# State-space stage: the decays multiplied into C and B, both parts of y summed in one pair of PSUM banks, the gate products between the convolutions, and the high spreads on ScalarE

## The chip, the cores and the metric

The kernel runs on one core of a Trainium2 chip. The metric is the time of one execution in microseconds (us), as the median of several runs. Its instructions go to TensorE (PE, whose weight loads the profile keeps apart as PEld), VectorE (DVE), ScalarE (ACT), GpSimd (POOL) and SyncE (SP, which issues the DMAs).

## The reference, cut to what matters

The program is attention, a feed-forward stage, a state-space stage and a second feed-forward stage on 2048 tokens of 512 channels, each behind a layer norm and with a residual. The change is in the state-space stage only. Its input width of 512 becomes 1024 gate channels, 1024 x channels, 16 of B, 16 of C and 16 step sizes dt; there are 16 heads of 64 channels.

```python
xBC = jax.nn.silu(causal_conv_of_4(xBC))
dt = jax.nn.softplus(dt + dt_bias)
A = -jnp.exp(A_log)
dA = jnp.exp(dt * A)
def step(h, inp):
    x_t, B_t, C_t, dt_t, dA_t = inp
    h = h * dA_t[:, :, None, None] + (dt_t[:, :, None] * x_t)[..., None] * B_t[:, None, None, :]
    y = jnp.einsum('bhpn,bn->bhp', h, C_t)
    return (h, y)
y = ys + D_skip[None, None, :, None] * x
y = y * jax.nn.silu(gate)
var = jnp.mean(y * y, axis=-1, keepdims=True)
y = y * jax.lax.rsqrt(var + EPS) * norm_w
return jnp.einsum('bld,do->blo', y, W_out)
```

The recurrence is computed by chunks of 128 tokens. In a chunk y has two parts: one from the tokens of the chunk (C times B, times the decay between two tokens, times dt·x), and one from the state that the chunk starts with (C times the state, times the decay since the chunk's start). The state then decays over the chunk and takes up B times dt·x, each token times its decay to the chunk's end.

## The kernel before

`build_qkv`, `build_attention`, `build_ffn`, `build_ssm` and `build_ffn` run one after the other. `build_ssm` goes over 4 blocks of 512 tokens, each of J = 4 chunks. The order of the work on every engine is written out by hand, in one function for each step, and semaphores tie the engines together; every engine's queue is taken in order. A product of two fp32 operands is three matmuls (high by high, low by high, high by low). PSUM holds two `proj` banks that rotate by the list `order`, two `seg` banks, `inside` (two banks) and `across` (two banks).

On PE a block runs:

- Nine **convolutions** (`convolved`, L1903, 12 matmuls each; number 0 makes B, C and dt, 1 to 8 make x). ACT copies each from PSUM (`fill`), DVE convolves it (L1704 to L1713), ACT takes the silu (L1560), PE turns it to rows of tokens (`rows`, L1917), ACT stores it (`store_tok`, L1575, L1580).
- Eight **gate halves** (`gate_half`, L1927, 12 matmuls each), two for each chunk. In the block's first part stand (0,0), (0,1) and (1,0); the five others stand between the chunks' own steps.
- Sixteen **segments** (`segment`, L1981, 2 matmuls each, four heads in each): the sums of log decays between pairs of tokens. Each needs a high and a low spread, made by POOL (L1493); DVE makes the high ones of chunk 0 (L1768). ACT turns the sums to decays (L1634), with DVE's product by C·B behind it (L1801).
- `decays` (L1966): three small products; ACT makes the decays from the chunk's start, to its end, and over it (L1641, L1647).
- For each chunk: `from_chunk` (L2019, 16 matmuls of 64 columns, into `inside`), `from_state` (L2005, 4 matmuls, one for each group of four heads, into `across`), `to_state` (L2029, 4 matmuls into `across` again), `turn_y` (L1934, 8 transposes into `inside`) and `project` (L1956, two halves of 12 matmuls).

On DVE a chunk (`chunk`) makes dt·x (L1789), the four products by C·B (L1801), `y_low` of the chunk before (L1681), sixteen small steps y += across·decay, one for each head (L1812), `add_out` (L1695), the state times its decay (L1820), y += inside (L1825), y times gate (L1828) and the state plus `across` (L1834). POOL makes y = x·D (L1505), dt·x times the decay to the end (L1512) and `gate_rms` (L1478). ACT takes the square (L1549), opens the gate (L1601) and copies the turned y to its high part (`turn_y`, L1544), after which DVE makes the low part and PE projects. Turning and projecting the last chunk of a block falls into the next block. Between blocks PE turns the next block's input (`turn_u`, L1891), which ACT and DVE split (L1721 is the low part); the next convolution 0 waits for that.

## Time and profile before

| what | value |
|---|---|
| median of 3 runs | 1892.42 us (1888.05 to 1894.23) |
| the profiled execution | 1890.12 us, of it the span 1888.4 us |
| PE busy | 1700.3 us (90%) |
| DVE busy | 1333.1 us (71%) |
| ACT busy | 1013.9 us (54%) |
| POOL busy | 557.4 us (30%) |
| state-space stage | 1023 to 1617 us of the span |
| its blocks (first matmul of convolution 0) | from 1039.8, 1198.2, 1334.8 and 1471.4 us |

The span is the stretch that the profiler records; 1.7 us of the execution's own time lie around it. Busy shares are means over stages with different limits, so a change in one stage is read from the rows of that stage. A matmul in a row of the timeline is listed with a modelled end; the time that it takes from PE is the distance from its start to the start of the next. An fp32 matmul leaves two records, so `x8` stands for four matmuls of that kind. A block is best read in three parts: **A** from convolution 0 to the first `from_chunk`, **B** from there to the fourth `from_chunk`, **C** from there to the next block.

### The profile page before, as it was taken

How to read it: one execution, taken by the hardware profiler on the slowest of the kernel's cores; microseconds unless marked ns; L12 is line 12 of the kernel's file. 1: busy time of each engine (PE TensorE's matmuls, PEld its weight loads, DVE VectorE, ACT ScalarE, POOL GpSimd, SP SyncE). 2: the span in 40 equal slices, each digit the busy share in tenths (PEclk: the TensorE clock that was granted, in tenths of full speed). 3: DMA queues.
4: the chain of work that ended last, by engine and by line, in shares of the span. 5: the costliest groups of instructions: out<-in, count | busy, mean ns of one | idle time of the engine just before them, and what ended most of it. 6: DMA issues, size and time to landing. Idle time of an engine off the chain costs nothing. (4 is left out here: it accounts for less than half of the span.)

```text
span 1888.4 us, 24997 instructions
## 1 busy us (share of the span) xinstructions
PE 1700.3 (90%) x8648; PEld 1152.9 (61%) x8648; DVE 1333.1 (71%) x1595; ACT 1013.9 (54%) x1474; POOL 557.4 (30%) x372
## 2 busy tenths in 40 slices
PE   6978999999999998899997589889889888799998
PEld 5743333444444444688886467667767666688886
DVE  5869999999999997343344787787787778243343
ACT  4568998899889874432222643443443533442221
POOL 5652211110001110540111456146056065450110
PEclk9989999999999999899998789989989989899999
DMA  3872221223311300520111400100100100521110
GB/s 108 227 226 61 55 75 46 52 58 105 79 35 52 73 7 29 175 90 26 67 67 55 142 1 23 45 0 22 45 0 22 45 6 22 166 76 67 67 45 23
DMA packets 62200, 122.04 MB, mean 65 GB/s; under 512 B 10896, under 2 KB 11024, under 8 KB 61968
## 3 DMA queue, kind: packets, MB, share of 16 engines
q1 hardware_dynamic: 62096, 120.73, 21.3%
q8 instruction: 56, 0.92, 0.2%
q14 instruction: 48, 0.39, 0.1%
HBM read 93.19 MB, written 27.39 MB: 64 GB/s over the span
## 5 line engine op out<-in xcount | busy, mean ns | idle before, releaser
L691 DVE TENSOR_TENSOR at_sums<-at_sums,at_probs 128x2048 f32<-128x2048 f32 x224 | 540.7, 2414 | 23.4 <-ACT at_probs L657 1.7
L657 ACT ACTIVATE at_probs<-at_lg 128x1024 f32<-128x1024 f32 x431 | 419.5, 1037 | 52.9 <-PE at_lg L773 46.0
L773 PE MATMUL at_lg<-q_stack,k_stack 128*128 128x512 f32 x1024 | 306.9, 418 | 37.3 <-ACT at_probs L657 25.8
L773 PEld LDWEIGHTS at_lg<-q_stack,k_stack 128*128 128x128 f32 x1024 | 176.0, 190 | 212.1 <-ACT at_probs L657 145.6
L1136 PE MATMUL f_gu_ps<-f_u_hi,f_gu_hi 128*128 128x512 f32 x704 | 280.6, 399 | 7.1 <-ACT f_gu_hi L1014 4.1
L1136 PE MATMUL f_gu_ps<-f_u_lo,f_gu_hi 128*128 128x512 f32 x704 | 280.5, 398 | 0.0
L784 PE MATMUL at_pv<-at_probs,v_all 128*32 128x512 f32 x2048 | 246.0, 598 | 0.0
L1075 DVE SCALAR_TENSOR_TENSOR f_h<-f_gu_ps,f_scale,f_act_g 128x512 f32<-128x512 f32 x88 | 66.0, 750 | 204.4 <-ACT f_act_g L1023 204.2
L606 POOL TENSOR_TENSOR at_enc<-at_pv_sb,at_inverse 128x512 f32<-128x512 f32 x15 | 42.5, 2836 | 465.6 <-DMA at_inverse<-den_inverse 465.6
L1023 ACT ACTIVATE f_act_g<-f_gu_ps,f_scale 128x512 f32<-128x512 f32 x88 | 60.6, 689 | 209.1 <-PE f_gu_ps L1136 209.1
L1136 PEld LDWEIGHTS f_gu_ps<-f_u_hi,f_gu_hi 128*128 128x128 f32 x704 | 133.9, 190 | 40.5 <-issue 5.9
L1136 PEld LDWEIGHTS f_gu_ps<-f_u_lo,f_gu_hi 128*128 128x128 f32 x704 | 133.7, 190 | 32.5
L1153 PE MATMUL f_acc<-f_dn_hi,f_h_hi 128*128 128x512 f32 x352 | 139.5, 396 | 0.0
L1153 PE MATMUL f_acc<-f_dn_hi,f_h_lo 128*128 128x512 f32 x352 | 139.2, 395 | 0.0
L1493 POOL TENSOR_TENSOR ss_spread_lo<-ss_upto,ss_la_lo 128x512 fp32r<-128x512 f32 x64 | 89.2, 1393 | 144.6 <-PE ss_seg L1981 78.1
L784 PEld LDWEIGHTS at_pv<-at_probs,v_all 128*32 128x32 f32 x2048 | 53.5, 109 | 123.3 <-issue 89.4
L1079 DVE TENSOR_TENSOR f_h_lo<-f_h,f_h_hi 128x512 fp32r<-128x512 f32 x88 | 66.3, 754 | 87.0 <-ACT f_h_hi L1028 87.0
L1028 ACT ACTIVATE f_h_hi<-f_h 128x512 fp32r<-128x512 f32 x88 | 55.7, 633 | 121.5 <-PE f_acc L1153 75.1
L1634 ACT ACTIVATE ss_mix<-ss_seg 128x512 f32<-128x512 f32 x64 | 36.8, 598 | 143.4 <-PE ss_inside L2019 90.7
L1801 DVE TENSOR_TENSOR ss_mix<-ss_mix,ss_cb 128x512 f32<-128x512 f32 x64 | 98.8, 1588 | 5.5 <-ACT ss_mix L1634 5.5
L1713 DVE SCALAR_TENSOR_TENSOR ss_mixed<-ss_line,ss_conv,ss_mixed 128x512 f32<-128x512 f32 x108 | 87.5, 810 | 2.6
L1493 POOL TENSOR_TENSOR ss_spread_hi<-ss_upto,ss_la_hi 128x512 fp32r<-128x512 f32 x48 | 62.2, 1297 | 78.8 <-PE ss_seg L1981 78.8
(222 smaller groups left out, 3058.3 us busy)
## 6 DMA issues: line engine op xcount, KB each, us to landing
q_stack<-qk_turned SPq DMA_DIRECT2D x64, 256.0 KB, 5.9
stage<-w_ffn SPq DMA_DIRECT2D x11, 768.0 KB, 7.7
f_stage<-w_ffn SPq DMA_DIRECT2D x11, 512.0 KB, 3.6
qk_turned<-qkv_rot_hi SPq DMA_DIRECT2D x4, 1280.0 KB, 5.0
qk_turned<-qkv_rot_lo SPq DMA_DIRECT2D x4, 1280.0 KB, 8.8
stage<-w_ffn SPq DMA_DIRECT2D x9, 512.0 KB, 3.7
qkv_x<-x SPq DMA_DIRECT2D x16, 256.0 KB, 4.8
k_stack<-qk_turned SPq DMA_DIRECT2D x16, 256.0 KB, 5.6
```

The lines of the kernel that those rows point to most:

```text
L657: act.activation(wide, lg[:, low:high + 1, :].rearrange("p h t -> p (h t)"), ACT.Exp, scale=SCALE).then_inc(exp_done, 1)
L691: dve.tensor_tensor(acc[:, :], first, probs[:, k % RING, :], ALU.add).then_inc(added, 1)
L773: last = pe.matmul(lg[:, bank, :], k_stack[:, u % KV_HEADS, s * P:(s + 1) * P], q_stack[u % 2][:, 2 * half + h, :], start=True, stop=True)
L784: last = pe.matmul(pv[h * HEAD:(h + 1) * HEAD, :], v_all[:, s, g * HEAD:(g + 1) * HEAD], probs[:, k % RING, h * BLOCK:(h + 1) * BLOCK], st ...
L1023: act.activation(act_g[:, :], gu_ps[:, slot(i), 0, :], ACT.Silu, scale=scale[:, 0, i:i + 1]).then_inc(silu_done, 1)
L1075: dve.scalar_tensor_tensor(out=h[:, :], in0=gu_ps[:, slot(i), 1, :], scalar=scale[:, 1, i:i + 1], in1=act_g[:, :], op0=ALU.mult, op1=ALU.m ...
L1079: dve.tensor_tensor(h_lo[:, i % 2, :], h[:, :], h_hi[:, i % 2, :].bitcast(F32), ALU.subtract).then_inc(h_split, 1)
L1136: last = pe.matmul(gu_ps[:, slot(i), half, :], w[:, i, k, cols], v[:, k, :], start=(parts == "hi" and k == 0 and n == 0), stop=(parts == ( ...
L1153: last = pe.matmul(acc[:, j, :], a[:, i % 2, cols], w[:, i, :], start=(i == 0 and n == 0), stop=(i == I_TILES - 1 and n == len(terms) - 1))
L1493: last = pool.tensor_tensor(dst[:, :, :], upto[:, :].unsqueeze(1).to_broadcast([P, PART, P]), log[:, q, p * PART:(p + 1) * PART].bitcast(F ...
L1713: ins = dve.scalar_tensor_tensor(out=dst[:, :], in0=src[:, k:k + BLOCK], scalar=conv_sb[:, n, k:k + 1], in1=dst[:, :], op0=ALU.mult, op1=A ...
L1801: dve.tensor_tensor(part, part, cb[:, q, :].unsqueeze(1).to_broadcast([P, PART, P]), ALU.mult).then_inc(mix_made, 1)
```

## The change

Only `build_ssm` changes.

- **Decays into C and B.** The products `decays` shrink to one (for the decays to the end). A new step `grow_sums` (16 matmuls with a weight of 32 equal columns and 128 moving columns, into the new bank `grow`) sums the logs from the chunk's start for every head; ACT exponentiates them (`growth`), and DVE multiplies them by C (`weigh_c`) for the four groups of heads at once. POOL multiplies B by the decays to the end for each head (`weigh_b`) in place of dt·x. `from_state` and `to_state` are now 16 matmuls of 64 columns each, one for each head.
- **One pair of banks for y.** `from_state` adds into `inside`, onto what `from_chunk` left there, and stands after it in PE's order. DVE's sixteen small steps go; `gated_y` adds `inside` once and multiplies by the gate. `across` gives its two banks to `to_add` and `grow`.
- **Gates between convolutions.** All eight gate halves stand between the convolutions and the first segments. The gate buffer holds four chunks. The weight pieces are read in that order.
- **High spreads on ScalarE.** Each is four activations of 128x128, a copy with a scale for each head; POOL makes low spreads only, and DVE none.
- **Order.** The state's update moves from DVE's end of a chunk to behind `y_low`, with the next dt·x behind it (`scale_x`). Projecting is one chunk later, and turning and the high and low part of y come within the chunk, the last chunk's at the end of its own block. `mix` now lies in the buffer of the convolution's lines, and y in that of the turned x.

The diff, cut to this (indentation shortened):

```diff
+    gates = [(0, 0), (1, 0), (0, 1), (1, 1), (2, 0), (2, 1), (3, 0), (3, 1)]
+    gates_before_last = gates.index((3, 0))
+    order = [("conv", 0), ("out", -1), ("conv", 1), ("gate", 0, 0), ("conv", 2), ("gate", 1, 0), ("conv", 3),
+     ("cb", 0), ("conv", 4), ("gate", 0, 1), ("conv", 5), ("gate", 1, 1), ("conv", 6), ("gate", 2, 0),
+     ("conv", 7), ("conv", 8), ("gate", 2, 1), ("gate", 3, 0), ("gate", 3, 1),
+     ("out", 0), ("out", 1), None, ("turn", 0), ("out", 2)]
...
+mix = work[:, 0:SSM_HEADS * P].rearrange("p (h t) -> p h t", t=P)
...
+gate = sb("gate", [P, J, INNER])
...
+y = x_tok
...
+tail_b = sb("tail_b", [P, SSM_HEADS, 32])
+growing = sb("growing", [P, 2, PART * P])
+grown, grown_c = [growing[:, k, :].rearrange("p (h t) -> p h t", t=P) for k in range(2)]
...
-across = ctx.enter_context(nc.psum_tensor("ss_across", [P, INNER], F32))
+to_add = ctx.enter_context(nc.psum_tensor("ss_to_add", [P, BLOCK], F32))
+grow = ctx.enter_context(nc.psum_tensor("ss_grow", [P, PART * P], F32))
...
+            pool.wait_ge(seg_done, J * PARTS * b + PARTS * q + p + PRIME)
+            pool.tensor_tensor(
+                spread[1][:, :, :], upto[:, :].unsqueeze(1).to_broadcast([P, PART, P]),
+                la_lo[:, q, p * PART:(p + 1) * PART].bitcast(F32).unsqueeze(2).to_broadcast([P, PART, P]),
+                ALU.mult).then_inc(spread_made, 1)
+
+        def weigh_b(b, q):
+
+            pool.wait_ge(state_done, J * b + q + PRIME)
+            pool.wait_ge(decay_made, b + 1 + PRIME)
+            pool.tensor_tensor(
+                tail_b[:, :, :], bc_tok[:, q, B_ROW:B_ROW + 32].unsqueeze(1).to_broadcast([P, SSM_HEADS, 32]),
+                tail_decay[:, q * SSM_HEADS:(q + 1) * SSM_HEADS].unsqueeze(2).to_broadcast(
+                    [P, SSM_HEADS, 32]), ALU.mult).then_inc(tail_b_made, 1)
...
+        def spread_high(b, q, p):
+
+            act.wait_ge(la_made, b + 1)
+            act.wait_ge(seg_done, J * PARTS * b + PARTS * q + p + PRIME)
+            for k in range(PART):
+                h = p * PART + k
+                last = act.activation(spread[0][:, k, :], upto[:, :], ACT.Copy,
+                                      scale=la_hi[:, q, h:h + 1].bitcast(F32))
+            last.then_inc(high_spread, 1)
...
+            act.activation(grown[:, :, :].rearrange("p h t -> p (h t)"), grow[:, :],
+                           ACT.Exp).then_inc(grow_exp, 1)
...
+            spread_high(b, 0, 0)
+            silu(b, 8)
+            seg_to_mix(b, 0, 0)
+            spread_high(b, 0, 1)
+            tail_decays(b)
+            store_tok(b, 8)
+            seg_to_mix(b, 0, 1)
+            spread_high(b, 0, 2)
+            seg_to_mix(b, 0, 2)
+            spread_high(b, 0, 3)
+            growth(b, 0)
+            seg_to_mix(b, 0, 3)
+            open_gate(b, (3, 0))
+            open_gate(b, (3, 1))
+            for q in range(J - 1):
+                spread_high(b, q + 1, 0)
+                spread_high(b, q + 1, 1)
+                seg_to_mix(b, q + 1, 0)
+                spread_high(b, q + 1, 2)
+                seg_to_mix(b, q + 1, 1)
+                square_y(b, q)
+                spread_high(b, q + 1, 3)
+                seg_to_mix(b, q + 1, 2)
+                high_y(b, q)
+                growth(b, q + 1)
+                seg_to_mix(b, q + 1, 3)
...
-            for h in range(SSM_HEADS):
-                cols = slice(h * SSM_HEAD, (h + 1) * SSM_HEAD)
-                i = q * SSM_HEADS + h
-                last = dve.scalar_tensor_tensor(out=y[:, cols], in0=across[:, cols],
-                                                scalar=decay[:, 0, i:i + 1], in1=y[:, cols],
-                                                op0=ALU.mult, op1=ALU.add)
-            last.then_inc(across_read, 1)
...
+            dve.tensor_tensor(grown_c[:, :, :], grown[:, :, :],
+                              c_rows[:, q * P:(q + 1) * P].unsqueeze(1).to_broadcast([P, PART, P]),
+                              ALU.mult).then_inc(grown_c_made, 1)
...
+            dve.tensor_tensor(y[:, q, :], y[:, q, :], inside[:, :], ALU.add).then_inc(inside_read, 1)
+            dve.wait_ge(inside_read, c + 1 + PRIME)
+            dve.wait_ge(gate_made, 2 * J * b + (gates_before_last if q < J - 1 else 2 * J) + PRIME)
+            dve.tensor_tensor(y[:, q, :], y[:, q, :], gate[:, q, :], ALU.mult).then_inc(gated, 1)
...
+            weigh_mix(b, 0, 0)
+            scale_x(b, 0)
+            weigh_mix(b, 0, 1)
+            weigh_mix(b, 0, 2)
+            weigh_c(b, 0)
+            weigh_mix(b, 0, 3)
             for q in range(J):
-                chunk(b, q)
+                if q < J - 1:
+                    weigh_mix(b, q + 1, 0)
+                gated_y(b, q)
+                if q < J - 1:
+                    weigh_mix(b, q + 1, 1)
+                    weigh_mix(b, q + 1, 2)
+                    gate_eps(b, q)
+                    y_low(b, q)
+                    next_state(b, q)
+                    scale_x(b, q + 1)
+                    weigh_c(b, q + 1)
+                    weigh_mix(b, q + 1, 3)
+                else:
+                    next_state(b, q)
+                    with dve.If(b < BLOCKS - 1):
+                        low_u(b + 1)
+                    gate_eps(b, q)
+                    y_low(b, q)
+                if q:
+                    add_out(b, q - 1)
...
+            for k in range(PART):
+                for g in range(GROUPS):
+                    h = PART * g + k
+                    last = pe.matmul(grow[32 * g:32 * g + 32, k * P:(k + 1) * P],
+                                     la[:, q, h:h + 1].to_broadcast([P, 32]), upto[:, :],
+                                     start=True, stop=True, tile_position=(0, 32 * g))
+            last.then_inc(grow_done, 1)
...
+            for pair in range(2):
+                for k in range(PART):
+                    for n, g in enumerate((pair, pair + 2)):
+                        rows = slice(32 * g, 32 * g + 32)
+                        h = PART * g + k
+                        if pair and k == 0:
+                            pe.wait_ge(across_half, 2 * c + n + 1)
+                        last = pe.matmul(inside[:, h * SSM_HEAD:(h + 1) * SSM_HEAD], grown_c[rows, k, :],
+                                         state[rows, k * SSM_HEAD:(k + 1) * SSM_HEAD],
+                                         start=False, stop=(pair == 1 and k == PART - 1),
+                                         tile_position=(32 * g, 0))
...
-                last = pe.matmul(inside[:, cols], mix[:, h, :], dtx[:, cols], start=True, stop=True)
+                last = pe.matmul(inside[:, cols], mix[:, h, :], dtx[:, cols],
+                                 start=(h % (SSM_HEADS // 2) == 0), stop=False)
...
+            for k in range(PART):
+                for g in range(GROUPS):
+                    h = PART * g + k
+                    last = pe.matmul(to_add[32 * g:32 * g + 32, k * SSM_HEAD:(k + 1) * SSM_HEAD],
+                                     tail_b[:, h, :], dtx[:, h * SSM_HEAD:(h + 1) * SSM_HEAD],
+                                     start=True, stop=True, tile_position=(0, 32 * g))
...
             convolved(b, 1)
             rows(b, 0)
+            gate_half(b, 0, 0)
             convolved(b, 2)
-            for n in range(3, CONV_TILES):
-                convolved(b, n)
-                if n == 4:
-                    products(b)
-                rows(b, n - 2)
-            gate_half(b, 0, 0)
-            rows(b, CONV_TILES - 2)
+            gate_half(b, 1, 0)
+            rows(b, 1)
+            convolved(b, 3)
+            products(b)
+            rows(b, 2)
+            convolved(b, 4)
+            gate_half(b, 0, 1)
+            rows(b, 3)
+            convolved(b, 5)
+            gate_half(b, 1, 1)
+            rows(b, 4)
+            convolved(b, 6)
+            gate_half(b, 2, 0)
+            rows(b, 5)
+            convolved(b, 7)
+            rows(b, 6)
+            convolved(b, 8)
+            gate_half(b, 2, 1)
+            rows(b, 7)
             segment(b, 0, 0)
-            gate_half(b, 0, 1)
-            rows(b, CONV_TILES - 1)
+            decays(b)
+            gate_half(b, 3, 0)
             segment(b, 0, 1)
-            from_state(b, 0)
-            decays(b)
+            rows(b, 8)
+            gate_half(b, 3, 1)
             segment(b, 0, 2)
-            gate_half(b, 1, 0)
+            grow_sums(b, 0)
             segment(b, 0, 3)
-            from_chunk(b, 0)
-            segment(b, 1, 0)
-            to_state(b, 0)
-            segment(b, 1, 1)
-            gate_half(b, 1, 1)
-            segment(b, 1, 2)
-            turn_y(b, 0)
-            from_state(b, 1)
-            segment(b, 1, 3)
-            project(b, 0, ("out", 0), 0)
-            project(b, 0, ("out", 0), 1)
-            for q in range(2, J):
-                segment(b, q, 0)
-                from_chunk(b, q - 1)
-                segment(b, q, 1)
-                gate_half(b, q, 0)
-                to_state(b, q - 1)
-                gate_half(b, q, 1)
-                segment(b, q, 2)
-                turn_y(b, q - 1)
+            for q in range(J - 1):
+                from_chunk(b, q)
+                segment(b, q + 1, 0)
                 from_state(b, q)
-                segment(b, q, 3)
-                project(b, q - 1, ("out", q - 1), 0)
-                project(b, q - 1, ("out", q - 1), 1)
+                segment(b, q + 1, 1)
+                if q:
+                    project(b, q - 1, ("out", q - 1), 0)
+                segment(b, q + 1, 2)
+                if q:
+                    project(b, q - 1, ("out", q - 1), 1)
+                turn_y(b, q)
+                to_state(b, q)
+                grow_sums(b, q + 1)
+                segment(b, q + 1, 3)
             from_chunk(b, J - 1)
+            from_state(b, J - 1)
+            to_state(b, J - 1)
             with pe.If(b < BLOCKS - 1):
                 turn_u(b + 1)
-            to_state(b, J - 1)
-        turn_y(BLOCKS - 1, J - 1)
+            project(b, J - 2, ("out", J - 2), 0)
+            project(b, J - 2, ("out", J - 2), 1)
+            turn_y(b, J - 1)```

PE's order between the projection of one chunk and the next `from_chunk`, before (`ss_across` is what `from_state` writes, `ss_seg` a segment):

```order
L1981 MATMUL ss_seg<-ss_spread_hi,ss_beyond_r 128x512
L1981 MATMUL ss_seg<-ss_spread_lo,ss_beyond_r 128x512
L1934 MATMUL ss_inside<-ident,ss_y 128x128 x8
L2005 MATMUL ss_across<-ss_state,ss_c_rows 128x256 x2
L2004 ISA
L2005 MATMUL ss_across<-ss_state,ss_c_rows 128x256
L2004 REGISTER_ALU
L2005 MATMUL ss_across<-ss_state,ss_c_rows 128x256
L1972 REGISTER_ALU
L1978 REGISTER_ALU
L1981 MATMUL ss_seg<-ss_spread_hi,ss_beyond_r 128x512
L1981 MATMUL ss_seg<-ss_spread_lo,ss_beyond_r 128x512
```

and after the change, from the end of a projection on:

```order
L2016 MATMUL ss_proj<-ss_w_hi,ss_y_lo 128x512
L1994 MATMUL ss_inside<-ident,ss_x_tok 128x128 x8
L2111 MATMUL ss_to_add<-ss_dtx,ss_tail_b 32x64 x16
L2051 MATMUL ss_grow<-ss_upto,ss_dt 32x128 x16
L2030 REGISTER_ALU
L2035 REGISTER_ALU
L2038 MATMUL ss_seg<-ss_spread_hi,ss_beyond_r 128x512
L2038 MATMUL ss_seg<-ss_spread_lo,ss_beyond_r 128x512
L2092 REGISTER_ALU
L2095 ISA
L2097 MATMUL ss_inside<-ss_dtx,ss_work 128x64 x4
```

Before, both halves of a projection stood between the last segment and `from_chunk`; now turned y (L1994) is followed by `to_state`, `grow_sums` and one segment only, and then by `from_chunk`.

DVE's order around the next dt·x, before:

```order
L1789 TENSOR_TENSOR ss_dtx<-ss_x_tok,ss_dt 128x1024
L1686 TENSOR_SCALAR ss_geps<-ss_ssq 128x1
L1799 ISA
L1801 TENSOR_TENSOR ss_mix<-ss_mix,ss_cb 128x512
L1799 REGISTER_ALU
L1801 TENSOR_TENSOR ss_mix<-ss_mix,ss_cb 128x512
L1681 TENSOR_TENSOR ss_y_lo<-ss_inside,ss_y_hi 128x1024
```

and after:

```order
L1838 TENSOR_TENSOR ss_work<-ss_work,ss_cb 128x512
L1736 TENSOR_SCALAR ss_geps<-ss_ssq 128x1
L1731 TENSOR_TENSOR ss_y_lo<-ss_inside,ss_y_hi 128x1024
L1867 TENSOR_TENSOR ss_state<-ss_state,ss_growing 128x256
L1872 TENSOR_TENSOR ss_state<-ss_state,ss_to_add 128x256
L1829 TENSOR_TENSOR ss_dtx<-ss_x_tok,ss_dt 128x1024
L1843 REGISTER_ALU
L1848 TENSOR_TENSOR ss_growing<-ss_growing,ss_c_rows 128x512
```

The next dt·x stood ahead of the low part of y; now it stands behind it and behind both steps of the state. On ACT, between chunk 0's last exponential and chunk 1's first:

```order
L1637 ACTIVATE ss_work<-ss_seg 128x512
L1610 REGISTER_ALU
L1615 ACT_TABLE_LOAD
L1615 ACTIVATE ss_gate<-ss_proj 128x512
L1610 REGISTER_ALU
L1615 ACTIVATE ss_gate<-ss_proj 128x512
L1624 ACTIVATE ss_spread_hi<-ss_upto,ss_la_hi 128x128 x4
L1621 REGISTER_ALU
L1624 ACTIVATE ss_spread_hi<-ss_upto,ss_la_hi 128x128 x4
L1634 REGISTER_ALU
L1637 ACT_TABLE_LOAD
L1637 ACTIVATE ss_work<-ss_seg 128x512
```

The last two gate halves and two high spreads stand there, with a table load on either side.

## Rows read from the trace of the kernel before

**Rows 1.** The page, busy time of each engine.

```profile
PE 1700.3 (90%) x8648; PEld 1152.9 (61%) x8648; DVE 1333.1 (71%) x1595; ACT 1013.9 (54%) x1474; POOL 557.4 (30%) x372
```

**Rows 2.** Windows: start:end, us, busy of PE, PEld, DVE, ACT, POOL, granted clock.

```profile
1040.00:1116.70 76.70, 53.85 (x210) 40.81 (x211) 58.92 (x76) 45.28 (x71) 35.34 (x17) 0.83 0.28 83
...
1334.80:1390.20 55.40, 50.69 (x234) 38.70 (x235) 39.92 (x79) 29.32 (x50) 7.61 (x6) 1.00 0.09 29
1390.20:1462.50 72.30, 64.77 (x326) 49.51 (x325) 57.74 (x106) 25.33 (x34) 50.92 (x36) 0.88 0.05 15
1462.50:1471.40 8.90, 7.07 (x65) 6.21 (x64) 7.92 (x19) 4.24 (x7) 0.00 (x0) 1.00 0.20 61
```

**Rows 3.** Group of the third block on PE: busy, mean ns, idle time, releasers.

```profile
L1981 PE MATMUL ss_seg<-ss_spread_hi,ss_beyond_r 128*128 128x512 f32 x16 | 7.9, 492 | 5.3 <-POOL ss_spread_lo L1493 3.8 <-ACT ss_x_tok L1580 1.4
```

**Rows 4.** Timeline of PE, third block: start, us, instruction.

```profile
1374.52 0.48 PE L1927 MATMUL ss_proj<-ss_w_hi,ss_u_hi 128*128 128x512 f32 x1
...
1377.40 0.60 PE L1917 MATMUL ss_seg<-ident,ss_mixed 128*128 128x128 f32 x4
...
1406.42 1.03 PE L1934 MATMUL ss_inside<-ident,ss_y 128*128 128x128 f32 x8
1407.39 1.53 PE L2005 MATMUL ss_across<-ss_state,ss_c_rows 32*128 32x256 f32 x8
1408.95 0.47 PE L1981 MATMUL ss_seg<-ss_spread_hi,ss_beyond_r 128*128 128x512 f32 x1
...
1462.47 3.68 PE L2019 MATMUL ss_inside<-ss_dtx,ss_mix 128*128 128x64 f32 x32
1465.99 1.04 PE L1891 MATMUL ss_proj<-ident,x_next 128*128 128x128 f32 x8
...
1467.83 0.64 PE L2029 MATMUL ss_across<-ss_tail_x,ss_bc_tok 128*32 128x256 f32 x8
```

**Rows 5.** Timeline of the weight loads, and the loads of two lines by source.

```profile
1428.45 0.30 PEld L2005 LDWEIGHTS ss_across<-ss_state,ss_c_rows 32*128 32x128 f32 x4 [0.17 <-issue]
...
L2005 PEld LDWEIGHTS ss_across<-ss_state,ss_c_rows x128: 181/182/184, 1110.5 to 1591.1; 32*128 32x128 f32 x128
...
L2019 PEld LDWEIGHTS ss_inside<-ss_dtx,ss_mix x512: 186/192/338, 1116.5 to 1602.3; 128*128 128x128 f32 x171
```

**Rows 6.** Groups of ACT in the third block, and one line of all blocks by source.

```profile
L1544 ACT ACTIVATE ss_y_hi<-ss_inside 128x1024 fp32r<-128x1024 f32 x4 | 4.1, 1024 | 2.4 <-PE ss_inside L1934 2.3
L1560 ACT ACTIVATE ss_mixed<-ss_mixed 128x512 f32<-128x512 f32 x8 | 5.1, 632 | 13.2 <-DVE ss_mixed L1713 13.1
L1634 ACT ACT_TABLE_LOAD x4 | 5.1, 1283 | 0.1
...
L1647 ACT ACTIVATE ss_state_decay<-ss_decay x16: 212/214/216, 1113.5 to 1524.1; 32x16 f32<-32x16 f32 x16
```

**Rows 7.** Groups of DVE in the third block.

```profile
L1681 DVE TENSOR_TENSOR ss_y_lo<-ss_inside,ss_y_hi 128x1024 fp32r<-128x1024 f32 x4 | 4.9, 1218 | 3.0 <-ACT ss_y_hi L1544 3.0
L1834 DVE TENSOR_TENSOR ss_state<-ss_state,ss_across 128x256 f32<-128x256 f32 x5 | 2.1, 416 | 2.6 <-PE ss_across L2029 2.6
```

**Rows 8.** Timelines of DVE and POOL, two places of the third block.

```profile
1387.77 7.59 DVE L1801 TENSOR_TENSOR ss_mix<-ss_mix,ss_cb 128x512 f32<-128x512 f32 x4
...
1452.86 1.28 DVE L1801 TENSOR_TENSOR ss_mix<-ss_mix,ss_cb 128x512 f32<-128x512 f32 x2
...
1452.91 2.13 POOL L1493 TENSOR_TENSOR ss_spread_hi<-ss_upto,ss_la_hi 128x512 fp32r<-128x512 f32 x1 [3.81 <-PE ss_seg L1981]
```

**Rows 9.** Windows: a projection at half and at full clock, a gate half at each.

```profile
1433.10:1441.40 8.30, 8.22 (x25) 6.55 (x26) 6.49 (x18) 0.00 (x0) 6.30 (x5) 0.66 0.00 0
1456.80:1462.50 5.70, 5.70 (x26) 4.55 (x26) 5.70 (x9) 0.60 (x1) 3.94 (x2) 1.00 0.00 0
1401.90:1405.90 4.00, 4.00 (x14) 3.04 (x12) 3.27 (x5) 3.63 (x5) 3.46 (x2) 0.67 0.00 0
1445.80:1448.70 2.90, 2.90 (x13) 2.06 (x11) 2.27 (x2) 1.30 (x3) 2.62 (x2) 1.00 0.28 81
```

346 lines of the change are left out of this document (148 added, 198 removed).

## The prediction

> **What bounds the kernel now.** The page comes first: PE is busy for 1700 us of the span, 90%, DVE for 71% [rows 1]. So in the state-space stage, too, time is PE's work plus what PE stands still or runs slowly. The windows of its parts come next [rows 2]. The third block stands for the middle ones: part A takes 55.4 us, B 72.3, C 8.9, together 136.6, and DVE is busy for 105.6 of them and POOL for 58.5. In A the clock is 1.00 and PE nearly full. In B DVE is busy for 57.7 of 72.3 us, POOL for 50.9, and the granted clock is 0.88. The first block's A is another case: 76.7 us with PE busy for 53.9 only, since weight pieces are still being split. The reader should see two different goods here: PE's work, which the change moves and increases, and PE's gaps in B, which it rearranges.
>
> **PE's prices.** From start to next start [rows 4]: a gate half or convolution 1374.52 to 1377.40, 2.88 us; `turn_y` 0.97; `from_state` 1.56; `from_chunk` 1462.47 to 1465.99, 3.52; `turn_u` 1.84; `to_state` 0.64. A segment is 0.47, two records at 0.235 like those of a gate half. A projection is 5.7 [rows 9].
>
> **Part A** gets five gate halves more, 5 × 2.88 = 14.4, and `grow_sums`; it loses `from_state` (1.6) and two small products (four records at a transpose's 0.12, 0.5). `grow_sums` isn't in the trace. It is 32 records of 128 columns, in four column groups like `to_state`, whose 8 records of 256 columns take 0.64: twice the columns, so about 1.2. Its ends: 0.9 (32 columns to load each time, four groups at once) and 3.5 (32 records at `from_chunk`'s pace). I take 1.2, since `to_state` is the nearest kind. The gates cover the silu waits of A, but new waits come: the first segment needs ACT's high spread, which stands behind stored x and silu; with two later ones I expect as much waiting as before, less 0.5. Part A: 14.4 + 1.2 − 1.6 − 0.5 − 0.5 = **+13.0**.
>
> **Part B, a steady chunk.** The five gate halves go from here. PE now runs `from_chunk` 3.5, segment 0.5, `from_state`, segment 0.5, half a projection 2.85, segment 0.5, the other half 2.85, `turn_y` 1.0. The new `from_state` has as many column-records as the old one but 32 weight loads instead of 8. The old loads took 182 ns each, but four of them started within 0.30 us, since two row groups load at once [rows 5]; 32 × 0.075 = 2.4, and I take 2.3. The ends are 1.6 (old price) and 3.5 (`from_chunk`'s pace).
>
> A rule speaks against this step. The Trainium skill, "TensorE: Matmul & The Clock Gate", section "LDWEIGHTS (loading the stationary operand)", says that a load costs by its columns and not by its rows, so that a 32-row weight of 128 columns loads no faster than a full one. By that, the trace agrees: 182 ns for 32x128 against 192 for 128x128 [rows 5]. Were these loads never side by side, the estimate for `from_state` would be 3.4 us and a block would be 4 us longer than in my sum.
>
> So turned y ends 14.0 us into the chunk. Behind it the order rows show a chain: ACT's high part 1.0 [rows 6], DVE's low part 1.22, the two steps of the state 0.85, then dt·x, as large as the low part, 1.22 [rows 7], and only then the next `from_chunk`. With handovers that is 4.6 us; PE has `to_state` 0.8, `grow_sums` 1.1 and a segment 0.5 to put beside it. This wait takes the place of those removed: before, 5.7 us of projection stood there, and dt·x stood ahead of the low part. The period is 14.0 + 4.6 = 18.6, plus 0.7 for contention: DVE's product by C·B took 1.9 us each at 1387.77 with POOL busy and 0.64 at 1452.86, where it was POOL's spread that took 2.13 [rows 8]. I take 19.3, with PE gaps of nearly 3 us in each.
>
> **Part B, chunk 0 to 1** has no projection, only some 10.6 us of PE work. ACT sets it: an exponential, a table load of 1.28, two gate halves at 0.63, two high spreads, another table load, the exponential. A high spread is four activations of 128x128, not in the trace: between 4 × 0.21 (32x16) and 4 × 0.63 (128x512) [rows 6]; by columns about 4 × 0.31 = 1.25. Then the same chain as above holds dt·x. I make it 20.0. B is then 20.0 + 2 × 19.3 = 58.6.
>
> The clock adds to it. Before, a projection took 8.3 us at a granted clock of 0.66 (a mix of the 1.2 and 2.4 GHz levels) and 5.7 at 1.00, a gate half 4.0 and 2.9 [rows 9]: 3.7 us lost in the block, after chunk 0 with its gaps and once more later. With gaps of 3 us in each chunk I keep 2.4. B = 61.0, against 72.3: **−11.3**.
>
> **Part C** holds `from_chunk` 3.5, `from_state` 2.3, `to_state` 0.8, `turn_u` 1.9, a projection 5.7 and `turn_y` 1.0, with 0.3 for handovers 15.5: **+6.6**. The projection covers the split of the next input. `to_state` is 32 records again but of 64 columns: ends 0.6 and 3.5, and 0.8 as its columns are the old ones.
>
> **What costs nothing.** DVE loses sixteen small steps and its high spreads, some 15 us in a block; POOL loses its high spreads and dt·x times decay, some 20. Neither engine sets B by its sum (57.7 and 50.9 of 72.3), so I give these no gain beyond the waits named. POOL's low spreads, which held segments for 3.8 us in the block [rows 3], cease to matter; ACT's high ones come in their place. ACT's busy time rises by about 20 us in a block, from 59 to 79 of some 145; it hides behind PE except between chunks 0 and 1. The nine convolutions, the rows and SP's loads stay as they are.
>
> **The sum.** Blocks 1 and 2: 13.0 − 11.3 + 6.6 = +8.3 each. Block 0: its A has 22.8 us of gaps, which hide part of the gates; between 0 and 13 I take +6, so 6.0 − 11.3 + 6.6 = +1.3. Block 3 has no next block to turn, so its C grows by 4.0: +5.7. Together 8.3 + 8.3 + 1.3 + 5.7 = 23.6. The profiled execution took 1890.1 us, which gives 1913.7; the median of the runs is 2.3 above it, so I say **1916 us**.
>
> **Rival 1, faster: the chunk chain is shorter.** The mechanism is the period between two `from_chunk`. At 18.6 in all three (no contention, chunk 0 to 1 no worse) and with no half clock left, B is 55.8, 5.2 less in each of 4 blocks. If the gates also cover 2.5 more of A's waits in three blocks, and block 0 hides all its gates (6.0), then 23.6 − 20.8 − 7.5 − 6.0 = −10.7: 1882 us. The sign turns where the mean period falls from 20.3 to 18.4, as 12 periods × 1.95 are the whole 23.6. For it: DVE and POOL lose a third of their work. Against it: PE has 2.4 us to cover a chain of 4.6. Chance 0.27.
>
> **Rival 2, slower: short matmuls have a floor.** `from_chunk`'s 32 records take 3.52 us, 0.11 each, for 64 columns [rows 4]. If that is a pace of issue and not of its 128-column weights, `from_state`, `to_state` and `grow_sums` take 3.5 each. A steady chunk is then 15.2 + 3.5 + 3.5 + 0.5 = 22.7, B +10, A +2.3, C +3.9: 16 in a block, 1980 us. Against it: `to_state`'s 8 records of 256 columns take 0.64, 0.08 each. Chance 0.13.
>
> On this the Trainium skill, same page, section "Wait — 56ns, not 53.3ns?", says that with hardware decode off the sequencer needs about 62 ns per matmul. That would make 2.0 us of 32 records, an estimate, and some 8 us over the stage; no row tells whether it holds here.
>
> **Rival 3, no change:** the terms cancel, with B at 55 to 57 or block 0 hiding its gates: 1887 to 1898. Chance 0.12.
>
> **How the numbers follow.** The forecast case has 0.48, its own range 1899 to 1936: `grow_sums`, `to_state` and `from_state` each up to 1 us off in 16 chunks, and block 0's gates. The range for all reaches from rival 1 a little beyond its time to well into rival 2: 1870 to 1965. About 0.3% of the time, 6 us, is what a measurement of this kernel can tell from no change. Faster by more: 0.27; within: 0.12; slower by more: 0.48 + 0.13 = 0.61.
>
> **What would show it.** Block starts 145 us apart in the middle, B near 61 and A near 68; PE waiting for dt·x by 2 to 3 us before each `from_chunk`; `from_state` 2.3, `grow_sums` 1.2 and `to_state` 0.8 from start to start; chunk 0 to 1 with ACT full; granted clock in B about 0.9. It is wrong if `from_chunk` waits for nothing, if A grows by under 10, or if small matmuls keep 0.11 us apart.

## The result, and the profile after

The changed kernel takes 1990.4 us (median of 4 runs, 1988.4 to 1994.1) against 1891.2 before (4 runs): the ratio is 1.053, with an interval of 1.050 to 1.055. The forecast was 1916, slower, with a range up to 1965. The direction was right, but the forecast rise of 24 us is a quarter of the real 99.

The page's busy times, answering to [rows 1]:

```profile
PE 1797.6 (90%) x9912; PEld 1257.8 (63%) x9912; DVE 1256.9 (63%) x1339; ACT 1071.9 (54%) x1714; POOL 459.7 (23%) x324
```

DVE and POOL are busy for 76 and 98 us less, and ACT for 58 us more. PE is busy for 97 us more, and that is nearly all of the 104 us by which the span of the profiled execution grew. The windows of parts A, B and C of the third block, answering to [rows 2] (start:end, us, busy of PE, PEld, DVE, ACT, POOL, granted clock, DMA), show where:

```profile
1383.80:1453.20 69.40, 62.92 (x314) 49.38 (x315) 37.27 (x76) 36.34 (x68) 6.66 (x6) 1.00 0.10 31
1453.20:1526.10 72.90, 64.23 (x481) 53.73 (x480) 38.63 (x47) 33.51 (x77) 24.09 (x21) 0.67 0.02 8
1526.10:1548.10 22.00, 21.21 (x144) 19.25 (x144) 11.08 (x16) 3.88 (x7) 3.78 (x3) 0.69 0.08 25
```

A grew by 14.0 us at the full clock (forecast 13.0). B took 72.9 us, 0.6 more than before (forecast 11.3 less), C 22.0, 13.1 more (forecast 6.6). Five gate halves and one projection have left B, 20 us of PE's work at the full clock for some 5 us of new work, and B is no shorter. DVE is busy for 38.6 of 72.9 us, so the sum of its work sets nothing here; the order of its steps still does, as its timeline below shows. What the reader should stop at is the last but two of the columns: the granted clock is 0.67 and 0.69, where B had 0.88 and C 1.00 in [rows 2].

One steady period of PE (a period is the time from one `from_chunk` to the next), with the end of the period before it, is read from its timeline (start, us, instruction, idle time before it and who ended it):

```profile
1493.81 1.03 PE L1994 MATMUL ss_inside<-ident,ss_x_tok 128*128 128x128 f32 x8
1494.77 0.65 PE L2111 MATMUL ss_to_add<-ss_dtx,ss_tail_b 128*32 128x64 f32 x32
1495.24 1.06 PE L2051 MATMUL ss_grow<-ss_upto,ss_dt 128*32 128x128 f32 x32
1497.82 0.47 PE L2038 MATMUL ss_seg<-ss_spread_hi,ss_beyond_r 128*128 128x512 f32 x1 [1.52 <-POOL ss_spread_lo L1489]
1498.13 0.40 PE L2038 MATMUL ss_seg<-ss_spread_lo,ss_beyond_r 128*128 128x512 f32 x1
1499.60 7.09 PE L2097 MATMUL ss_inside<-ss_dtx,ss_work 128*128 128x64 f32 x32 [1.07 <-DVE ss_dtx L1829]
1506.44 0.77 PE L2038 MATMUL ss_seg<-ss_spread_hi,ss_beyond_r 128*128 128x512 f32 x1
1507.02 0.63 PE L2038 MATMUL ss_seg<-ss_spread_lo,ss_beyond_r 128*128 128x512 f32 x1
1507.57 4.07 PE L2079 MATMUL ss_inside<-ss_state,ss_growing 32*128 32x64 f32 x32
1511.58 0.80 PE L2038 MATMUL ss_seg<-ss_spread_hi,ss_beyond_r 128*128 128x512 f32 x1
...
1517.12 0.40 PE L2038 MATMUL ss_seg<-ss_spread_hi,ss_beyond_r 128*128 128x512 f32 x1
```

`turn_y`, `to_state` (0.5) and `grow_sums` (1.06) run at full speed. Then PE waits for 1.5 us, runs a segment of 0.7, waits for 1.1, and from there everything takes double: `from_chunk` 6.84 us from start to start where it had 3.52 [rows 4], a segment 1.13, not 0.47, and `from_state` 4.0. Half a projection takes 4.5 and not 2.85, as the clock comes back in it. The full clock lasts until the next gap.

DVE's timeline of the next such gap shows the chain that the prediction named:

```profile
1522.57 1.22 DVE L1731 TENSOR_TENSOR ss_y_lo<-ss_inside,ss_y_hi 128x1024 fp32r<-128x1024 f32 x1 [2.23 <-ACT ss_y_hi L1556]
1523.71 0.74 DVE L1867 TENSOR_TENSOR ss_state<-ss_state,ss_growing 128x256 f32<-128x256 f32 x1
1524.49 0.42 DVE L1872 TENSOR_TENSOR ss_state<-ss_state,ss_to_add 128x256 f32<-128x256 f32 x1
1524.83 1.22 DVE L1829 TENSOR_TENSOR ss_dtx<-ss_x_tok,ss_dt 128x1024 f32<-128x1024 f32 x1
```

The low part of y, the two steps of the state, dt·x: from the end of turned y on PE (1521.4) to `from_chunk` (1526.2) are 4.8 us, forecast 4.6.

Only the second of PE's two waits is the one for dt·x. The first, 1.5 us, is for POOL's low spread of the fourth segment, which stands behind `weigh_b` in POOL's queue, and that in turn waits for `to_state` on PE:

```profile
1495.54 1.05 POOL L1498 TENSOR_TENSOR ss_tail_b<-ss_bc_tok,ss_tail_decay 128x512 f32<-128x512 f32 x1 [7.61 <-PE ss_to_add L2111]
1496.54 1.04 POOL L1489 TENSOR_TENSOR ss_spread_lo<-ss_upto,ss_la_lo 128x512 fp32r<-128x512 f32 x1
```

It does not set the start of `from_chunk`, since dt·x is ready only at 1499.45 (DVE's step starts at 1498.23 and takes 1.22 there, too); it decides where in the gap the segment runs.

### The profile page after: what moved, and what is told of

It is laid out like the page before. It is cut to its first block and busy times, and to the rows that moved or that the text cites. A ratio compares the mean times of both kernels' runs of the same rounds, so it can differ in the third digit from the quotient of the medians.

```text
span 1992.4 us, 27551 instructions
## 1 busy us (share of the span) xinstructions
PE 1797.6 (90%) x9912; PEld 1257.8 (63%) x9912; DVE 1256.9 (63%) x1339; ACT 1071.9 (54%) x1714; POOL 459.7 (23%) x324
## 5 line engine op out<-in xcount | busy, mean ns | idle before, releaser
L1838 DVE TENSOR_TENSOR ss_work<-ss_work,ss_cb 128x512 f32<-128x512 f32 x64 | 69.0, 1078 | 123.9 <-ACT ss_work L1637 123.9
L1624 ACT ACTIVATE ss_spread_hi<-ss_upto,ss_la_hi 128x128 fp32r<-128x128 f32 x256 | 81.5, 391 | 106.1 <-PE ss_seg L2038 106.1
L1489 POOL TENSOR_TENSOR ss_spread_lo<-ss_upto,ss_la_lo 128x512 fp32r<-128x512 f32 x64 | 68.3, 1067 | 299.2 <-PE ss_seg L2038 208.8
L2097 PE MATMUL ss_inside<-ss_dtx,ss_work 128*128 128x64 f32 x512 | 96.3, 375 | 12.9 <-DVE ss_dtx L1829 12.9
L2097 PEld LDWEIGHTS ss_inside<-ss_dtx,ss_work 128*128 128x128 f32 x512 | 93.9, 286 | 18.8 <-issue 18.1
```

What stands on the lines that cost most here:

```text
L1489: pool.tensor_tensor(spread[1][:, :, :], upto[:, :].unsqueeze(1).to_broadcast([P, PART, P]), la_lo[:, q, p * PART:(p + 1) * PART].bitcast( ...
L1624: last = act.activation(spread[0][:, k, :], upto[:, :], ACT.Copy, scale=la_hi[:, q, h:h + 1].bitcast(F32))
L1838: dve.tensor_tensor(part, part, cb[:, q, :].unsqueeze(1).to_broadcast([P, PART, P]), ALU.mult).then_inc(mix_made, 1)
L2097: last = pe.matmul(inside[:, cols], mix[:, h, :], dtx[:, cols], start=(h % (SSM_HEADS // 2) == 0), stop=False)
```

## The experiments

Two theories stood at first, and a third as a foil. **Theory 1**: the clock falls because the small matmuls (64 columns in `from_chunk`, `from_state` and `to_state`) now lie together. **Theory 2**: it falls because PE stands idle for 2.6 us ahead of `from_chunk`, in a thin stretch (one of little work). **Theory 3**: small matmuls are slow at any clock. The table gives the third block of every kernel, its parts by the starts of convolution 0, of the first and of the fourth `from_chunk`, and the granted clock of a window over the whole block. The total is the median of the runs; the other columns are read from the one profiled execution of each kernel.

| kernel | total, us | against before (interval) | A | B (its periods) | C | clock |
|---|---|---|---|---|---|---|
| before | 1891 | 1 | 55.4 | 72.2 (26.4, 25.2, 20.7) | 8.9 | 0.94 |
| changed | 1990.4 | 1.053 (1.050 to 1.055) | 69.4 | 72.9 (21.2, 25.1, 26.6) | 22.0 | 0.81 |
| fill_gap | 1938.2 | 1.025 (1.024 to 1.027) | 69.4 | 65.1 (21.0, 21.3, 22.8) | 16.1 | 0.92 |
| fill_elsewhere | 2006.5 | 1.062 (1.059 to 1.065) | 69.5 | 77.4 (23.5, 27.0, 26.9) | 20.2 | 0.85 |
| quarter_from_state | 1964.1 | 1.038 (1.037 to 1.040) | 69.4 | 67.0 (19.9, 23.5, 23.7) | 20.6 | 0.84 |
| projection_between | 1984.9 | 1.050 (1.048 to 1.052) | 69.4 | 68.5 (20.2, 24.4, 23.9) | 23.0 | 0.85 |
| state_early | 1941.3 | 1.026 (1.021 to 1.031) | 69.4 | 68.6 (21.6, 25.1, 21.9) | 15.7 | 0.86 |
| early_and_fill | 1919.0 | 1.015 (1.013 to 1.017) | 69.4 | 61.6 (19.2, 24.2, 18.2) | 16.0 | 0.93 |
| spreads_on_gpsimd | 2010.6 | 1.066 (1.063 to 1.068) | 69.0 | 74.3 (21.0, 26.5, 26.9) | 23.7 | 0.82 |
| gates_back | 1913.3 | 1.012 (1.010 to 1.015) | 58.6 | 69.2 (24.9, 23.1, 21.2) | 15.7 | 0.93 |
| gates_tuned | 1895.3 | 1.002 (1.001 to 1.003) | 57.0 | 61.2 (20.3, 21.9, 19.0) | 17.0 | 0.96 |
| gates_tuned_filled | 1891.2 | 1.000 (0.998 to 1.001) | 57.4 | 65.6 (21.8, 23.3, 20.5) | 15.9 | 0.93 |
| before_filled | 1879.4 | 0.994 (0.992 to 0.995) | 55.4 | 69.1 (24.9, 23.6, 20.6) | 8.9 | 1.00 |

**fill_gap** adds work and changes nothing else.

```diff
+def fill_gap(b, q, count):
+    dst = bank(b, ("out", q))
+    for _ in range(count):
+        pe.matmul(dst[:, :], w_hi[:, W_OUT:W_OUT + P], w_hi[:, W_OUT:W_OUT + C], start=True, stop=True)
 grow_sums(b, q + 1)
+fill_gap(b, q, 4)
 segment(b, q + 1, 3)
+fill_gap(b, q, 4)
```

> The changed kernel, plus eight spare matmuls of 512 columns in PE's idle time before each from_chunk of chunks 1 to 3 (four behind grow_sums, four behind the fourth segment, 1.9 us of work at full clock in 2.6 us of idle time); their result is overwritten unread, and the output stays whole. Theory 1 (the granted clock falls because from_chunk, from_state, to_state and grow_sums, all of small matmuls, lie together): part B stays near 73 us at a granted clock near 0.65, total within 15 us of the 1990 of the change. Theory 2 (the clock falls because of the 2.6 us of idle time ahead of from_chunk): the clock in B rises over 0.85, a steady chunk takes 19 to 20 us in place of 25 to 26.5, total 1930 to 1950. Theory 3 (the small matmuls are slow at any clock, 0.11 to 0.22 us each): no change but the spare work, 1990 to 2005.

96 matmuls more, and 52 us less. The same place in its timeline:

```profile
1461.48 0.47 PE L2043 MATMUL ss_seg<-ss_spread_hi,ss_beyond_r 128*128 128x512 f32 x1 [0.40 <-POOL ss_spread_lo L1489]
1461.80 0.40 PE L2043 MATMUL ss_seg<-ss_spread_lo,ss_beyond_r 128*128 128x512 f32 x1
1462.03 1.08 PE L2024 MATMUL ss_proj<-ss_w_hi 128*128 128x512 f32 x4
1463.26 3.92 PE L2102 MATMUL ss_inside<-ss_dtx,ss_work 128*128 128x64 f32 x32
...
1468.31 2.87 PE L2084 MATMUL ss_inside<-ss_state,ss_growing 32*128 32x64 f32 x32
1471.11 0.80 PE L2043 MATMUL ss_seg<-ss_spread_hi,ss_beyond_r 128*128 128x512 f32 x1
```

`from_chunk` is back at 3.9 us, or 4.4 to the next start with a wait of 0.5 behind it. The clock now falls later, within `from_state` (2.8 us; the record behind it takes 0.60 us to the next start where it takes 0.32 at 1461.48), and the two steady periods are shorter by 3.8 us each. Theory 3 is out. The total is the one of theory 2, but its other numbers were not quite reached: the periods are 21.3 and 22.8, not 19 to 20, and the clock in B is 0.82, not over 0.85. Filling the gap gives back the larger part; what is left may come from the small matmuls (theory 1) or from the waits of 0.4 and 0.5 us that stay; this run does not tell.

**fill_elsewhere** is the control: the same eight matmuls ahead of `turn_y`.

```diff
 project(b, q - 1, ("out", q - 1), 1)
+fill_gap(b, q, 8)
 turn_y(b, q)
```

> The changed kernel with the same eight spare matmuls of 512 columns in each period as in fill_gap, but behind the projection and ahead of turn_y, where PE has work anyway; the idle time before from_chunk stays. A control for fill_gap. If it is the idle and thin stretch between turn_y and from_chunk that costs the clock (theory 2), this brings nothing: clock in B at 0.65 to 0.7, each of 12 periods longer by up to 1.9 us, 1990 to 2015. If any dense work in the period would hold the clock (rival), it gains like fill_gap did: under 1955.

16 us more, in the upper half of what theory 2 gave; steady periods of 27. The clock in B is 0.74, a little above the 0.65 to 0.7 expected. It is the place of the spare work that counts, not its amount.

**quarter_from_state** thins out the other suspect: `from_state` runs for 4 of 16 heads, and the kernel leaves out the rest.

```diff
-for k in range(PART):
+for k in range(1):
     for n, g in enumerate((pair, pair + 2)):
```

> The changed kernel with from_state for one head of each group only (4 of 16 matmuls); 12 of 16 heads get no part from the state, so the time lacks that work. Theory 1: from_state falls from 4.1 us to about 1, and with less small work behind from_chunk the clock in B rises to 0.75 or more; total 1915 to 1940. Theory 2: the clock in B stays at 0.65, only the 3 us of each of 16 chunks go: 1940 to 1950. Theory 3: the same 3 us, and from_chunk keeps its 6 to 7 us.

1964 us: 26 us less, 1 to 3 in a period, and 20.6 in C for 22.0. The records taken out, 24 of 32, cost 3.0 us at half clock, so no more than their own time is gained; neither theory's number was met, and theory 1's not by far. The clock in B went from 0.67 to 0.72, in the whole block from 0.81 to 0.84.

**projection_between** parts the small matmuls from each other.

```diff
 from_chunk(b, q)
 segment(b, q + 1, 0)
+if q:
+    project(b, q - 1, ("out", q - 1), 0)
 from_state(b, q)
 segment(b, q + 1, 1)
-if q:
-    project(b, q - 1, ("out", q - 1), 0)
-segment(b, q + 1, 2)
 if q:
     project(b, q - 1, ("out", q - 1), 1)
+segment(b, q + 1, 2)
 turn_y(b, q)
```

> The changed kernel with the first half of the projection (12 matmuls of 512 columns) moved from behind from_state to between from_chunk and from_state, nothing else. Theory 1: the small matmuls no longer lie together, the clock in B rises to 0.75 or more, a chunk loses 3 us or more, total 1940 to 1970. Theory 2: the idle time stays, so the clock and the time stay, 1980 to 2000. Theory 3: 1985 to 1995.

It moved a segment along as well, which the expectation did not say: the third one had to go behind the second half of the projection, to leave its spreads the time. 5 us less in total, which theory 2 allows and theory 1 does not. In the third block B fell by 4 us and C rose by 1; the last block even got 2.4 us longer. Parting the small matmuls alone did not hold the clock here. The test is not a clean one: the move also lengthened PE's waits in the gap from 1.5 and 1.1 us to 2.0 and 1.4, and this may hide a gain by theory 1.

**state_early** shortens the chain.

```diff
 from_state(b, q)
+to_state(b, q)
 segment(b, q + 1, 1)
...
 turn_y(b, q)
-to_state(b, q)
 grow_sums(b, q + 1)
...
+next_state(b, q)
+scale_x(b, q + 1)
 weigh_mix(b, q + 1, 1)
 weigh_mix(b, q + 1, 2)
 gate_eps(b, q)
 y_low(b, q)
-next_state(b, q)
-scale_x(b, q + 1)
 weigh_c(b, q + 1)
```

(On POOL `weigh_b` moves ahead of the third low spread, so that the fourth no longer stands behind it.)

> The changed kernel with to_state directly behind from_state on PE, and the state's two steps and the next dt*x ahead of y_low on DVE, so that the wait for dt*x before from_chunk goes and the chain behind turn_y is only the high and the low part of y. The time from the end of turn_y to from_chunk falls from 4.8 to about 3.0 us. Theory 1: the clock in B stays below 0.75, and the gain is the 1.8 us in each of 12 chunk periods, total 1965 to 1975. Theory 2: with a third of the idle time left the clock rises over 0.8 and 5 us or more go from each period, total under 1935. Theory 3: as theory 1, 1965 to 1975.

1941 us, between the two numbers: 49 less than the change, where the wait alone would explain 20 to 25. The time from turned y to `from_chunk` fell to 2.7 us, and `from_chunk` now waits for the low part of y for 0.9 us in steady periods. C went from 22.0 to 15.7, all of it at the full clock; the last period from 26.6 to 21.9, with the fall now in the middle of `from_chunk`; the middle period kept its 25.1, with `from_chunk` at half clock behind waits of 2.2 and 1.7 us in period 0. The last period and part C begin behind the same wait, and only the first of them slows:

```profile
1474.83 4.64 PE L2097 MATMUL ss_inside<-ss_dtx,ss_work 128*128 128x64 f32 x32 [0.93 <-DVE ss_y_lo L1731]
...
1496.73 3.78 PE L2097 MATMUL ss_inside<-ss_dtx,ss_work 128*128 128x64 f32 x32 [0.93 <-DVE ss_y_lo L1731]
```

Shorter waits went with a later fall, or with none. But a wait's length alone does not decide it.

**early_and_fill** puts both together.

> state_early and fill_gap together. In state_early 1.7 us of idle time are left in a period (0.74 by segment waits and 0.93 before from_chunk) and the clock was half for 41 to 44 us in a block. Theory 2: with eight spare matmuls there the half clock goes almost entirely (under 15 us in a block), a steady period is 19 to 20 us, total 1900 to 1920. Rival (the small matmuls from from_chunk to to_state now lie together in one stretch of 7 us, and that alone halves the clock): half clock stays over 25 us in a block, total over 1925.

1919 us, in the expected range at its upper end. The half clock did not go almost entirely: by the granted clocks of 0.94 and 0.93 it is still some 17 and 20 us in the two middle blocks, between the 15 of theory 2 and the 25 of the rival. The periods of the third block are 19.2, 24.2 and 18.2. The last one and the start of part C ran at the full clock:

```profile
1470.89 1.08 PE L2056 MATMUL ss_grow<-ss_upto,ss_dt 128*32 128x128 f32 x32
1471.90 1.20 PE L2024 MATMUL ss_proj<-ss_w_hi 128*128 128x512 f32 x4
1472.93 0.39 PE L2043 MATMUL ss_seg<-ss_spread_hi,ss_beyond_r 128*128 128x512 f32 x1
1473.17 0.40 PE L2043 MATMUL ss_seg<-ss_spread_lo,ss_beyond_r 128*128 128x512 f32 x1
1473.40 1.09 PE L2024 MATMUL ss_proj<-ss_w_hi 128*128 128x512 f32 x4
1474.33 3.68 PE L2102 MATMUL ss_inside<-ss_dtx,ss_work 128*128 128x64 f32 x32
1477.94 2.34 PE L2084 MATMUL ss_inside<-ss_state,ss_growing 32*128 32x64 f32 x32
1480.21 0.65 PE L2116 MATMUL ss_to_add<-ss_dtx,ss_tail_b 128*32 128x64 f32 x32
1480.80 0.66 PE L1949 MATMUL ss_proj<-ident,x_next 128*128 128x128 f32 x4
```

Here every price of the prediction can be read at the full clock: `from_chunk` 3.6, `from_state` 2.27, `to_state` 0.59, `grow_sums` 1.0, a period of 18.2. And 6.5 us of small matmuls lie in one run and the clock holds, which speaks against theory 1 in its simple form. One period earlier, spare matmuls stand on both sides of the segment as well, and yet the clock falls within `from_chunk` (4.9 us to the next start), behind a wait of 1.2 us for the low part of y:

```profile
1431.93 5.14 PE L2102 MATMUL ss_inside<-ss_dtx,ss_work 128*128 128x64 f32 x32 [1.22 <-DVE ss_y_lo L1731]
1436.83 0.77 PE L2043 MATMUL ss_seg<-ss_spread_hi,ss_beyond_r 128*128 128x512 f32 x1
```

**spreads_on_gpsimd** prices another part of the change: `spread_high` goes from ACT, and POOL makes the high spread ahead of the low one.

> The changed kernel with the high spreads made by GpSimd, ahead of the low ones, as in three chunks of four of the kernel before; all else as changed. It prices that part of the change. If ScalarE's spreads are worth their move, segments wait longer here (a pair of spreads takes GpSimd 2.1 us or more against 1.3), the period grows by 1 us or more and the time with it: 2000 to 2030. If the part is worth nothing, 1985 to 1995; if the shared work of GpSimd and VectorE is no burden and chunk 0 to 1 is freed of ScalarE's chain, faster: 1970 to 1985.

20 us slower than the change, ratios 1.066 and 1.053, as expected. The clock is alike (0.82), and a middle block takes 167 to 169 us, not 164. High spreads on ScalarE are worth their place.

**gates_back** replaces the spare work by real work. On top of `state_early`, five gate halves go back into the periods.

```diff
 from_chunk(b, q)
 segment(b, q + 1, 0)
+if gate_mid[q]:
+    gate_half(b, *gate_mid[q])
 from_state(b, q)
 to_state(b, q)
...
 grow_sums(b, q + 1)
+gate_half(b, *gate_end[q])
 segment(b, q + 1, 3)
```

with `gate_mid = [(1, 1), (2, 1), None]` and `gate_end = [(2, 0), (3, 0), (3, 1)]`; the lists of banks and pieces and ACT's order follow, and (0,0), (0,1) and (1,0) stand ahead of chunk 0.

> state_early with five gate halves moved from part A back into the chunk periods, real work of 512 columns in place of the spare: one between from_chunk and from_state in periods 0 and 1, one between grow_sums and the fourth segment in all three, and gate (1,0) ahead of chunk 0 as before. Theory 2: no idle time is left behind turn_y, the clock in B is above 0.9, A is 55 to 58 us, B 63 to 66, C 15.5, a middle block 134 to 139, total 1870 to 1895, level with the kernel before or better. Rival (ScalarE's table loads and gates in the periods set the pace): periods of 24 us and more, B over 72, total over 1915.

1913 us: 28 less than `state_early`, with more of ScalarE's table loads, but a miss: over the 1870 to 1895 of theory 2 and just under the rival's 1915. C came as expected. A is 58.6, just above its range, the clock in B is 0.88, not above 0.9, a middle block takes 143.5 us, not 134 to 139, and B is 69.2, not 63 to 66, most of it by a first period of 24.9. In its timeline PE waits there for 2.6 us for a spread, and twice ahead of chunk 0, for 1.9 and 1.1 us.

**gates_tuned** takes these waits on. The gate half of period 0 goes between the second and the third segment, the first high spread of the chunk after next ahead of ACT's gates, and chunk 0's first high spread ahead of ACT's copy of the last convolution.

> gates_back with three steps moved: the gate half of period 0 between the second and the third segment (PE stood there for 2.6 us), the first high spread of the next chunk ahead of the gate on ScalarE (PE waited 0.5 to 1.0 us for it), and chunk 0's first high spread two convolutions earlier (1.9 us). Theory 2 (thin and idle stretches cost their own time and the clock behind them): period 0 falls from 24.9 to 20 to 22 us, A from 58.6 to 56 to 57.5, a middle block from 143.5 to 136 to 140, total 1880 to 1900. Rival (ScalarE paces the periods): a middle block stays over 141, total over 1903.

1895 us: 95 of the 99 us are won back. The third block takes 135.2 us against 136.6 before, the second 136.8 against 136.7; the first block takes 162.9 against 158.4 and keeps what is left of the loss.

**gates_tuned_filled** adds eleven spare matmuls ahead of chunk 0.

```diff
 gate_half(b, 0, 1)
+fill_gap(7)
 segment(b, 0, 1)
...
 grow_sums(b, 0)
+fill_gap(4)
 segment(b, 0, 3)
```

> gates_tuned with eleven spare matmuls of 512 columns ahead of chunk 0, where PE still stood for 1.8 and 1.1 us (seven ahead of the second segment, four ahead of the fourth). Theory 2: the half clock left in a block (14 us) goes, period 0 falls from 20.4 to 18.5 to 19.5 and the others to 19 to 22, a middle block takes 131 to 134 us, total 1870 to 1886, about level with before_filled. Rival (what is left of half clock comes from period 0 itself, which is thin): the clock record and the time stay, 1890 to 1900.

A miss, and the rival's number: 1891 us. The waits ahead of chunk 0 are filled, the clock there is 1.00, and yet it falls within period 0 as before. In that period `from_chunk`, a wait of 0.9, `from_state` and `to_state` follow each other with only one segment between:

```profile
1396.68 3.90 PE L2109 MATMUL ss_inside<-ss_dtx,ss_work 128*128 128x64 f32 x32
1401.45 0.77 PE L2050 MATMUL ss_seg<-ss_spread_hi,ss_beyond_r 128*128 128x512 f32 x1 [0.87 <-ACT ss_spread_hi L1624]
...
1402.57 4.07 PE L2091 MATMUL ss_inside<-ss_state,ss_growing 32*128 32x64 f32 x32
1406.58 1.08 PE L2123 MATMUL ss_to_add<-ss_dtx,ss_tail_b 128*32 128x64 f32 x32
```

That the 4 us between the medians of the two kernels come from the filled waits is not shown: in the profiled executions the stage, from convolution 0 to the first matmul of the next stage, takes 583.6 us with the spare work and 582.1 without it.

**before_filled** carries the theory to the kernel before, with 11 + 4 + 4 + 6 spare matmuls in the waits of its part B.

```diff
 if h % PART == 0:
+    if q == 0 and h in (2 * PART, 3 * PART):
+        fill_gap(b, ("gate", 1, 1), 3)
     pe.wait_ge(mix_made, PARTS * c + h // PART + 1 + PRIME)
...
 to_state(b, 0)
+fill_gap(b, ("gate", 1, 1), 5)
 segment(b, 1, 1)
...
 from_state(b, q)
+fill_gap(b, ("out", q - 1), 4)
 segment(b, q, 3)
+if q == 2:
+    fill_gap(b, ("out", q - 1), 6)
```

> The kernel before the change, with spare matmuls of 512 columns in PE's idle time of part B: six inside the first from_chunk, five behind the first to_state, four behind from_state of chunks 2 and 3 (and none elsewhere but six more ahead of the projection of chunk 1, where PE stood for 1.5 us). Theory 2 holds for this kernel too: its 17 us of half clock in a block fall to under 7, the projection of chunk 1 takes 5.7 us and not 8.3, B falls from 72.3 to 67 to 70, total 1870 to 1882. Rival (the half clock hides behind waits for VectorE here, so that a faster PE waits longer): B stays within 1 us, total 1886 to 1895.

1879 us, faster than both kernels: 0.994 of the kernel before (0.992 to 0.995), a small gain but one outside the noise. The window over its part B, to be held against [rows 2]:

```profile
1381.40:1450.50 69.10, 64.84 (x350) 49.04 (x349) 56.67 (x106) 25.21 (x34) 50.55 (x36) 1.00 0.05 15
```

The granted clock is 1.00 for 0.88, a middle block takes 133.4 us for 136.6, and the projection of chunk 1 starts at 1422.9 and has its last matmul at 1428.4, where it took 8.3 us in [rows 9].

## Why the prediction was wrong

**The step that failed is the clock term.** It put 2.4 us of half clock into B and nothing into C; by the rows before, 3.7 had been lost. B was forecast as 58.6 us without this term and took 72.9, so 14.3 us stand where 2.4 were put. The reason given was "with gaps of 3 us in each chunk I keep 2.4". In one steady period of the changed kernel (1499.60 to 1526.19, 26.6 us) the half clock costs, against the full prices: `from_chunk` 6.84 − 3.5, the two segments behind it and behind `from_state` 1.2 together, `from_state` 4.0 − 2.3, half a projection 4.5 − 2.85: 3.3 + 1.2 + 1.7 + 1.7 = 7.9. Without it the period is 18.7, and the forecast for it was 18.6 and 0.7 of contention. Part C is read from its own start:

```profile
1526.19 6.69 PE L2097 MATMUL ss_inside<-ss_dtx,ss_work 128*128 128x64 f32 x32 [1.08 <-DVE ss_dtx L1829]
1532.81 4.07 PE L2079 MATMUL ss_inside<-ss_state,ss_growing 32*128 32x64 f32 x32
1536.81 1.08 PE L2111 MATMUL ss_to_add<-ss_dtx,ss_tail_b 128*32 128x64 f32 x32
1537.82 1.12 PE L1949 MATMUL ss_proj<-ident,x_next 128*128 128x128 f32 x4
...
1540.73 0.48 PE L2016 MATMUL ss_proj<-ss_w_hi,ss_y_hi 128*128 128x512 f32 x1
```

`from_chunk`, `from_state`, `to_state` and, with the first record behind it, `turn_u` lose 3.1 + 1.7 + 0.4 + 1.2 = 6.4, and 22.0 − 6.4 is 15.6, forecast as 15.5. The prediction had found the gap, "nearly 3 us" in each period (2.6 measured), and had priced it once, as a wait. It had to be priced a second time, as what comes behind it. That the clock is the cause is shown: the same steps have their forecast prices where the granted clock is 1.00 (`early_and_fill`), filling the gap with useless work wins 52 us, and filling another place loses 16.

**A wait that was taken for gone.** POOL's low spreads were to "cease to matter". PE still waits for them for 3.7 us in B (3.8 before, [rows 3]), now in the gap, and for ACT's high spreads for 1.7:

```profile
L2038 PE MATMUL ss_seg<-ss_spread_hi,ss_beyond_r 128*128 128x512 f32 x12 | 7.7, 639 | 5.4 <-POOL ss_spread_lo L1489 3.7 <-ACT ss_spread_hi L1624 1.7
```

In the steady periods this hides within the chain of dt·x.

**The terms that held.** A +14.0 for +13.0 in the middle blocks; in the first block +9.2 for +6 (that block took 21.7 us more in all, forecast 1.3, with granted clocks of 0.73 in B and 0.64 in C). `from_state` 2.27 us (taken 2.3), `grow_sums` 1.0 (1.2), `to_state` 0.5 to 0.6 (0.8), a high spread 1.28 (1.25), the chain behind turned y 4.8 (4.6), the projection one chunk later in C.

**Chunk 0 to 1** came at 21.2 where 20.0 was forecast (20.2 and 20.1 in the first two blocks), and that this is near is luck. ACT was waited for only for 1.7 us, and PE itself ran at half clock through most of the period, at a granted clock of 0.60 over the whole:

```profile
1453.27:1474.47 21.20, 17.74 (x145) 14.47 (x144) 11.70 (x13) 14.36 (x31) 6.38 (x7) 0.60 0.00 1
```

**The contention term** of 0.7 was not needed: DVE has room in the steady period, and no wait of PE for its slow product (2.39 at 1499.97, the first behind dt·x) shows in the timeline.

**The rivals.** Rival 2 (1980 us) is the nearest in time and wrong in mechanism. It took 0.11 us for a floor of small matmuls; `to_state` runs its 32 records of 64 columns in 0.6 us at the full clock, less than 0.02 each, so there is no floor of 0.11; that time goes with the full-height weights of 128 columns in `from_chunk`, as far as these rows tell. The rule that was cited beside it, 62 ns for each matmul with hardware decode off (the Trainium skill, "TensorE: Matmul & The Clock Gate", section "Wait — 56ns, not 53.3ns?"), does not bind here either, by the same row: 0.6 us for 16 matmuls is 37 ns each. Rival 1 (1882 us, no half clock left) named the lost clock as one of its terms. With the clock held, and the chain shortened as well, `early_and_fill` shows periods of 18.2, below its 18.6; but nothing in the change itself holds the clock, and the result lies far from it.

**The rule on weight loads** (the Trainium skill, same page, section "LDWEIGHTS (loading the stationary operand)") prices a load at its columns divided by 1.2, in ns: 107 ns for 128 columns, which gave the estimate of 3.4 us for 32 loads one after the other. The pace of `from_chunk`, 0.11 us a record, agrees with that price, though a load is listed with 192 ns [rows 5]. `from_state` took 2.27 us, 0.07 a record: less than one load after the other would take, so its loads do lie side by side.

**What stays open.** How much of the clock's fall is due to idle time and how much to thin work was not settled by a single number. The gap ahead of `from_chunk` is the greater part (`fill_gap` against `fill_elsewhere`), but filling it takes away the idle time and the thinness at once. And with waits filled ahead of chunk 0, the clock still fell in period 0 of `gates_tuned_filled`, and in `state_early` the same wait of 0.9 us stands before a `from_chunk` that slows midway (1474.8, 4.4 us to the next start) and before one that does not (1496.7, 3.7 us). In `early_and_fill` it fell at the start of the middle period, with spare work in the gap ahead of it. The first block's extra half clock and its loss of 4 us in `gates_tuned` stay open.

## What to carry to other kernels

A gap on TensorE costs itself, and a second time if the work behind it runs at half clock: in the period read above, 2.6 us of idle time were followed by 7.9 us more of the same work. So when dense work is moved out of a loop to shorten it, ask what it was holding up: five gate halves and a projection, 20 us of work, left part B, and B got no shorter. Where a wait can't be removed, try to put real work into it, as `gates_back` and `gates_tuned` did; spare matmuls in a free bank do as a test, and here even paid.

## What the runs showed of the hardware

- Useless matmuls made two kernels faster: 96 in the changed one by 52 us, and 25 in each block of the kernel before by 12 us (1891.7 to 1879.4).
- 32 records of 64 columns in four column groups (`to_state`) take 0.59 us, in two row groups (`from_state`) 2.27, and with full-height weights (`from_chunk`) 3.5 to 3.6; at half clock 1.0, 4.0 and 6.8.
- Two idle stretches of 1.5 and 1.1 us, with one segment of 0.7 between them, behind 2.5 us of small and transposing matmuls, were followed by half the granted clock right behind them, in each steady period. Theirs was not the only such place: in `early_and_fill` one wait of 1.2 us behind four 512-column matmuls was, too, and in `state_early` one wait of 0.9 us was in one period and was not in part C.
